# Remainders, epsilon additions and the order behind attention in a one-core attention and gated-step kernel

### What does this kernel compute?

```python
def layernorm(x):
    return (x - mean(x)) / sqrt(var(x) + 1e-5)

def attn(x):                       # x: (1, 2048, 128)
    q, k, v = heads(x @ W_w.T + W_b)        # 16 heads of 64
    p = softmax(q @ k.T * 64 ** -0.5)
    return merge(p @ v) @ out_w.T + out_b

def ffn(z, c0):                    # the scan has one step (x has a leading 1)
    f = sigmoid(z @ wf.T + c0 @ uf.T + bf)
    i = sigmoid(z @ wi.T + c0 @ ui.T + bi)
    g = tanh(z @ wc.T + c0 @ uc.T + bc)
    c = f * c0 + i * g
    return tanh(z @ wo.T + c @ uo.T + bo)

x1 = x + layernorm(attn(layernorm(x)))
y = x1 + layernorm(ffn(layernorm(x1), c0))
```

### Which lines change?

The remainders of steps 0 and 1 are computed by GpSimd instead of VectorE, and VectorE waits for both (`lo_ready` 2) behind its early maxima. The addition of epsilon to the variances moves from GpSimd to VectorE, right behind the moments. The places in `after` are new, the third quarter's `z_norm` and `shift` leave or change place, TensorE's wait for the constants of the second set of values is dropped for the first pair, and the eight small matmuls that turn the denominators become transposes.

```diff
@@ -61,21 +61,22 @@
     in_rounds = {21: (("attn_moments", 0),), 22: (("x1_shifted", 0), ("z_moments", 0)), 23: (("z_norm", 0),),
                  24: (("attn_moments", 1),), 25: (("x1_shifted", 1), ("z_moments", 1)), 26: (("z_norm", 1),),
                  27: (("bias_rows", 0),), 29: (("attn_moments", 2),),
-                 30: (("x1_shifted", 2), ("z_moments", 2), ("shift", 2)), 31: (("z_norm", 2),)}
+                 30: (("x1_shifted", 2), ("z_moments", 2), ("shift", 2))}
 
 
 
     after = (
-        (("gate_i", 0), ("gate_g", 24), ("gate_f", 32), ("h_z", 50), ("mix", 61), ("c", 68), ("h", 88),
-         ("h_moments", 108), ("h_rstd", 122), ("h_norm", 139), ("y", 150)),
-        (("gate_g", 41), ("gate_i", 70), ("mix", 101), ("gate_f", 106), ("h_z", 123), ("c", 132), ("h", 145),
-         ("h_moments", 164), ("h_rstd", 178), ("h_norm", 192), ("y", 211)),
-        (("x1", 20), ("zT", 62), ("z_copy", 69), ("gate_i", 79), ("gate_f", 98), ("gate_g", 115), ("mix", 157),
-         ("h_z", 173), ("c", 176), ("h", 194), ("h_moments", 218), ("h_rstd", 232), ("h_norm", 247), ("y", 258)),
-        (("numerators", -5), ("sums", 9), ("out", 15), ("recips", 16), ("attn", 25), ("attn_moments", 49),
-         ("attn_rstd", 63), ("x1_shifted", 77), ("shift", 88), ("z_moments", 89), ("z_rstd", 102), ("z_norm", 121),
-         ("x1", 133), ("zT", 136), ("z_copy", 144), ("gate_g", 155), ("gate_i", 164), ("mix", 184), ("gate_f", 185),
-         ("c", 203), ("h_z", 204), ("h", 216), ("h_moments", 235), ("h_rstd", 248), ("h_norm", 265), ("y", 276)))
+        (("gate_i", 29), ("gate_g", 38), ("gate_f", 55), ("h_z", 64), ("mix", 66), ("c", 74), ("h", 92),
+         ("h_moments", 114), ("h_rstd", 129), ("h_norm", 146), ("y", 157)),
+        (("gate_i", 0), ("gate_f", 47), ("gate_g", 77), ("mix", 108), ("h_z", 120), ("c", 139), ("h", 148),
+         ("h_moments", 171), ("h_rstd", 186), ("h_norm", 205), ("y", 231)),
+        (("z_norm", 10), ("x1", 15), ("zT", 86), ("z_copy", 88), ("gate_g", 103), ("gate_i", 111), ("gate_f", 133),
+         ("mix", 164), ("c", 184), ("h_z", 185), ("h", 199), ("h_moments", 218), ("h_rstd", 233), ("h_norm", 255),
+         ("y", 266)),
+        (("numerators", -5), ("sums", 9), ("out", 19), ("recips", 21), ("attn", 31), ("attn_moments", 53),
+         ("attn_rstd", 67), ("x1_shifted", 83), ("z_moments", 94), ("z_rstd", 109), ("z_norm", 127), ("zT", 142),
+         ("z_copy", 145), ("gate_g", 159), ("gate_i", 168), ("gate_f", 176), ("mix", 191), ("c", 198), ("shift", 202),
+         ("h_z", 209), ("h", 222), ("x1", 240), ("h_moments", 242), ("h_rstd", 257), ("h_norm", 273), ("y", 284)))
 
     def tail(self):
         items = [(at, c, stage) for c, stages in enumerate(self.after) for stage, at in stages]
@@ -324,10 +325,7 @@
         @block.gpsimd
         def _(pool):
             def rstd_of(kind, c):
-                of, to = (attn_moments, attn_rstd) if kind == ALN else (moments, rstd)
-                pool.wait_ge(moments_ready[kind], c + 1)
-                nc.gpsimd.tensor_scalar(var_eps[:, 4 * c:4 * c + 4], of[:, 4 * c:4 * c + 4, 1], EPS, None,
-                                        ALU.add).then_inc(var_ready[kind], 1)
+                to = attn_rstd if kind == ALN else rstd
                 pool.wait_ge(var_ready[kind], c + 1)
                 nc.gpsimd.tensor_tensor(to[:, 4 * c:4 * c + 4], var_eps[:, 4 * c:4 * c + 4], minus_half[:, :],
                                         ALU.pow).then_inc(rstd_ready[kind], 1)
@@ -402,6 +400,11 @@
                                         ALU.add).then_inc(v_biased, 1)
             for h in range(2):
                 value_lo(0, h)
+
+            for g in range(2):
+                pool.wait_ge(hi_ready, g + 1)
+                nc.gpsimd.tensor_tensor(probs_lo[:, g, :], probs[:, g, :], probs_hi[:, g, :].bitcast(F32),
+                                        ALU.subtract).then_inc(lo_ready, 1)
 
             pool.wait_ge(first_lo, 8)
             pool.wait_ge(vec_in, 16)
@@ -605,6 +608,9 @@
                 for j in range(4):
                     ins = nc.vector.bn_aggr(to[:, 4 * c + j, :], stats[:, 4 * c + j, :])
                 ins.then_inc(moments_ready[kind], 1)
+                ve.wait_ge(moments_ready[kind], c + 1)
+                nc.vector.tensor_scalar(var_eps[:, 4 * c:4 * c + 4], to[:, 4 * c:4 * c + 4, 1], EPS, None,
+                                        ALU.add).then_inc(var_ready[kind], 1)
 
             def normalise(kind, c, dst, src):
                 ve.wait_ge(rstd_ready[kind], c + 1)
@@ -796,8 +802,8 @@
             write_row(0)
             for i in range(plan.early):
                 chunk_of_max(1, i)
-                if i in (3, 5):
-                    lo_step(i // 2 - 1)
+
+            ve.wait_ge(lo_ready, 2)
 
             def k_last(q):
 
@@ -892,7 +898,7 @@
                 p, k = q // R, q // 8
                 if q % R == 0:
                     pe.wait_ge(v_lo, 2 * p + 2)
-                    pe.wait_ge(values_set, 8)
+                    pe.wait_ge(values_set, 4 if p == 0 else 8)
                 if q % 8 == 0 and k > 0:
                     for e in range(2):
                         pe.wait_ge(numer_ready[e], k)
@@ -1092,9 +1098,9 @@
                     pe.wait_ge(last_numer, 2)
                     for j in range(4):
                         for e in range(2):
-                            ins = nc.tensor.matmul(ps[:, SUMS, 2 * j + e:2 * j + e + 1],
-                                                   numer[DH:DH + 1, e * CH + j * P:e * CH + (j + 1) * P],
-                                                   ident[DH:DH + 1, DH:DH + 1], start=True, stop=True)
+                            ins = nc.tensor.transpose(ps[:, SUMS, 2 * j + e:2 * j + e + 1],
+                                                      numer[DH:DH + 1, e * CH + j * P:e * CH + (j + 1) * P],
+                                                      ident[DH:DH + 1, DH:DH + 1])
                     ins.then_inc(sums_full, 1)
                 elif stage == "out":
```

### What did one profiled run look like?

How to read it: one execution, slowest core, us unless ns; L and a number is a source line. 1 busy time by engine, 2 the same in 40 slices (tenths; PEclk the granted TensorE clock), 3 DMA queues, 4 the chain that set the end, 5 groups by cost and what they waited for, 6 DMA issues and landing times.

```text
span 1475.5 us, 31683 instructions
## 1 busy us (share of the span) xinstructions
PE 1456.2 (99%) x12905; PEld 1202.7 (82%) x12905; DVE 1378.0 (93%) x1480; ACT 1162.0 (79%) x1199; POOL 208.7 (14%) x153
## 2 busy tenths in 40 slices
PE   9999999999999999999999999999999999999997
PEld 5687787778878888788987799877997889998765
DVE  8999999999999999999999999999999999999877
ACT  5788788877887878878788788887788878887884
POOL 7000320010200101001200012001010001000233
PEclk9999999999999999999999999999999999999998
DMA  1010222211222220122220222221122221032221
GB/s 49 1 7 4 10 15 9 11 6 12 8 8 11 9 14 5 7 11 9 16 8 4 8 9 16 9 10 5 13 9 9 10 9 6 5 60 11 8 9 29
DMA packets 19361, 17.31 MB, mean 12 GB/s; under 512 B 9936, under 2 KB 15568, under 8 KB 19216
## 3 DMA queue, kind: packets, MB, share of 16 engines
q1 hardware_dynamic: 19216, 15.28, 19.8%
HBM read 5.71 MB, written 1.05 MB: 5 GB/s over the span
## 4 chain that ended last, share of the span: by engine, by line
PE 95%; DVE 3%; issue 1%; POOL 1%; ACT 0%; DVEq 0%; ACTq 0%; POOLq 0%
PE ps L883 47%; PE ps L842 32%; PE ps L926 8%; PE ps L1000 6%; DVE chunk_max L646 1%; PE ps L850 1%; DVE chunk_max L788 1%; DVE xn L613 0%; DVE stats L602 0%; POOL rstd L332 0%; POOL var_eps L329 0%; DVE x_sb L730 0%; DVE xn L763 0%; DVE attn L715 0%; PE ps L1106 0%
## 5 line engine op out<-in xcount | busy, mean ns | idle before, releaser
L670 DVE TENSOR_TENSOR probs_lo<-probs,probs_hi 128x1024 fp32r<-128x1024 f32 x512 | 649.4, 1268 | 66.4 <-ACT probs_hi L468 58.8
L461 ACT ACTIVATE probs<-ps 128x1024 f32<-128x1024 f32 x512 | 525.7, 1027 | 232.0 <-PE ps L842 231.1
L646 DVE TENSOR_REDUCE chunk_max<-ps 128x2 f32<-128x1024 f32 x496 | 603.3, 1217 | 1.9 <-PE ps L926 1.8
L468 ACT CAST probs_hi<-probs 128x1024 fp32r<-128x1024 f32 x512 | 537.4, 1050 | 16.3
L842 PE MATMUL ps<-staged 64*128 64x512 f32 x3072 | 468.9, 396 | 0.9 <-ACT probs L461 0.9
L883 PE MATMUL ps<-probs_hi,values_hi 64*65 64x512 f32 x2040 | 448.6, 395 | 0.5 <-ACT numer L566 0.4
L883 PE MATMUL ps<-probs_lo,values_hi 64*65 64x512 f32 x2040 | 444.9, 390 | 0.0
L883 PE MATMUL ps<-probs_hi,values_lo 64*65 64x512 f32 x2040 | 444.0, 389 | 0.0
L842 PEld LDWEIGHTS ps<-staged 64*128 64x128 f32 x3072 | 323.2, 185 | 51.6 <-ACT probs L461 12.0
L926 PE MATMUL ps<-staged 64*128 64x512 f32 x1024 | 224.7, 393 | 3.6 <-DVE chunk_max L646 2.0
L883 PEld LDWEIGHTS ps<-probs_lo,values_hi 64*65 64x65 f32 x2040 | 181.0, 132 | 56.8
(11 more groups left out here) (117 smaller groups left out, 586.4 us busy)
## 6 DMA issues: line engine op xcount, KB each, us to landing
recip<-recip SPq DMA_DIRECT2D x31, 256.0 KB, 11.1
wp<-in_w_pair_dram SPq DMA_DIRECT2D x8, 257.0 KB, 2.7
x_first<-in_x_dram SPq DMA_DIRECT2D x4, 256.0 KB, 3.8
out_dram<-xn SPq DMA_DIRECT2D x4, 256.0 KB, 2.3
ffn<-in_w_ffn_dram SPq DMA_DIRECT2D x1, 832.0 KB, 14.3
wo<-in_w_out_dram SPq DMA_DIRECT2D x8, 64.0 KB, 1.8
max_rows<-minus_max SPq DMA_DIRECT2D x32, 4.0 KB
sums<-numer SPq DMA_DIRECT2D x31, 4.0 KB, 2.0
```

Source lines behind the costliest of these rows:

```text
L461: nc.scalar.activation(probs[:, g % 2, :].rearrange("p (b c) -> p b c", c=CH), ps[:, SC:SC + 2, :], ACT.Exp, scale=SCALE).then_inc(probs_r ...
L468: nc.scalar.copy(probs_hi[:, g % 4, :], probs[:, g % 2, :]).then_inc(hi_ready, 1)
L646: nc.vector.tensor_reduce(chunk_max[:, k % 2, :, t, c], ps[:, a:a + 2, :], AX.X, ALU.max).then_inc(aux_free, 2)
L670: nc.vector.tensor_tensor(probs_lo[:, g % 4, :], probs[:, g % 2, :], probs_hi[:, g % 4, :].bitcast(F32), ALU.subtract).then_inc(lo_ready, 1)
```

### What were the times without the change?

| what | value |
|---|---|
| time, median of 3 runs | 1477.16 us (1476.42 to 1477.48) |
| the profiled execution's own time | 1477.3 us |
| its span in the trace | 1475.5 us |
| TensorE (PE) busy | 1456.2 us, 99% |
| VectorE (DVE) busy | 1378.0 us, 93% |
| ScalarE (ACT) busy | 1162.0 us, 79% |
| GpSimd (POOL) busy | 208.7 us, 14% |
| chain that ended last | PE 95%, DVE 3%, issue 1%, POOL 1% |

### What did the forecast say?

TensorE was taken to bound the middle, VectorE and the hops to GpSimd the two ends. Gains of 1.9 + 2.3 (2.6 minus 0.3) + 0.3 = 4.5 us took 1477.2 to 1472.7 us, range 1470.2 to 1475.6.

### Faster or slower?

New time over old: 0.9966, so close to no change.

The changed kernel takes 1471.47 us (median of 7 runs, 1471.21 to 1472.76) against 1477.07 us (7 runs, 1476.35 to 1477.48): ratio 0.9966, 95% interval 0.9954 to 0.9978. The medians differ by 5.6 us, the means, by which the ratio goes, by 5.0 us. The profiled execution took 1472.76 us with a span of 1469.5 us, 6.0 us under the span before. That trace of the kernel before is one of its longer executions: 45 others, run beside the experiments, had spans of 1474.1 to 1476.3 us with a median of 1474.7, 5.3 us above the changed kernel's median span of 1469.4.

The account below looks back on a forecast made before the run.

Parts of the forecast that it names:

- Ahead of attention: Before attention's steady part: taking both 1.22 us remainders off VectorE starts the first weighted sums 1.9 us earlier, all kept.
- The copy of the last heads: Behind attention: VectorE copies the heads near 1440.9, before normalising the third quarter; output product starts near 1442.6, 1.4 us earlier.
- that of the sums: Ahead of the output product: the denominators' 1.94 us should about halve as transposes, an estimate from half the records.
- Epsilon on VectorE: Addition of epsilon leaves GpSimd (0.57 us in one hop) for a VectorE operation put at 0.15 us.
- three hops: On the last quarter's chain: three hops to GpSimd shortened by about 0.4 us each, 1.2 us together.
- the small operations that VectorE gains: In the last quarter: VectorE has little idle time and gains about 0.6 us of small operations, counted as minus 0.3 us.
- The 0.3 us expected of the same move at the kernel's start: At the first normalisation: the hops there, with epsilon off GpSimd, counted as 0.3 us.

### Why was the prediction right, and which step in it was wrong?

The forecast was 4.5 us less, 1472.7 us; measured are 5.6 us less by the medians, 1471.47 us, and 6.0 us less between the spans of the two traces. The main cause is that VectorE, in two places, had work of low urgency ahead of something TensorE waited for. Ahead of attention, taking two remainders out from between the maxima brought 2.10 us. Behind it, copying the last heads before normalising the third quarter, together with shorter sums of the denominators, brought the output product 1.84 us forward and kept it at full clock, where it took 0.92 us less. A further 1.20 us came on VectorE behind that product.

**Ahead of attention: right.** The forecast said that two remainders of 1.22 us stand between the early maxima, that GpSimd ends them just in time, and that 1.9 us reach the end. GpSimd ended them at 43.22 us, and VectorE its last early maximum at 43.65. From the reduction of the row maxima to the next projection the kernel took 14.30 us before, 12.20 us changed, and again 14.30 us with the start alone put back (1473.65 us in all). The 512 steps then took 1394.3 us before and after, with TensorE busy 99% of the time, so the 2.1 us were kept, as far as the 0.8 us by which those steps vary from trace to trace can tell. Part of the start is a wait that the forecast did not name: TensorE no longer waits for the constants of the second set of values, which are now written 1.0 us behind the first weighted sum (45.25 against 44.27 us). It was put back only together with the remainders.

**The copy of the last heads: right in place, too small in size.** The forecast had the output product start 1.4 us earlier because VectorE copies the heads ahead of the third quarter's normalisation, and because the denominators take less time. It started 1.84 us earlier (3.37 us behind the last weighted sum before, 1.53 now). The term that was too small is that of the sums: they were put at half of 1.94 us and took 0.65 us as transposes. Matmuls there, with all else new, lengthened the tail (from the last weighted sum to VectorE's end) by 1.29 us. Moving that one normalisation back ahead of the copy, with all else new, lengthened the tail by 3.17 us, to 1474.73 us in all. The 3.17 us are of a trace in which the clock fell too; the shorter executions of that kernel lie 1.5 to 2.3 us above the changed one. The parts don't simply add up to the 3.95 us made behind attention: with the old order the short sums only end in a longer wait for the copy.

**The clock: not seen.** The forecast priced the pause ahead of the output product at its own length. In the kernel before, TensorE's granted clock fell to 0.50 at 1444.0, after a pause of 0.48 us, and stayed there until about 1447.4; the product took 2.07 us at half clock and 1.15 us at full clock in the changed kernel. So in these traces the product alone cost 0.92 us more. With the normalisation put back the clock fell as well, and the work behind the product took 1.54 us longer, with VectorE waiting 1.7 us for the gates. With the old sums in the new order (1.94 us of them, no pause) it did not fall. The Trainium skill, TensorE: Matmul & The Clock Gate, Part 1, describes a gate with two levels that follows how busy TensorE was; the 0.50 and 1.00 of these rows agree. How much of the 5.6 us is the clock's over many executions stays open: those of the kernel before with a mean granted clock of 0.999 have spans of 1474.1 to 1475.3 us, and those with 0.997 have 1474.3 to 1476.1.

**Epsilon on VectorE: wrong.** The forecast credited three hops to GpSimd on the last quarter's chain with 0.4 us each, 1.2 us together, less 0.3 us for the small operations that VectorE gains. Put back on GpSimd alone, the addition made the tail 0.52 us shorter (27.68 us against 28.20), and the kernel took 1471.52 us, the same within its interval. Three things were missed. First, GpSimd is held up by VectorE's `mix`, a multiplication with two inputs in SBUF that is issued right behind the moments: the addition took 0.57 us there (0.23 us where VectorE had no such instruction), and when the addition is gone it is the power that waits and takes 1.38 us. With `mix` and `c` (the gates' element-wise steps) moved away the power took 1.01 us after the same idle time. So the first hop, from the moments to the residual sum, became 0.12 us shorter and not 0.4. Second, VectorE pays about 0.2 us for each addition (0.49 us from the start of the last aggregations to the next instruction, against 0.29 us without it). Third, the hops were priced in the old order and credited in the new one. In the old order VectorE stood idle 2.2 us for GpSimd behind the output product, and there the stretch was 0.74 us shorter with the addition on VectorE; the new order had already filled that time with other work. The Trainium skill, SBUF — State Buffer, Who interferes with whom, says that a VectorE instruction with two SBUF inputs contends with a GpSimd instruction that reads SBUF; these runs agree, with 1.38 against 1.01 us. The 0.3 us expected of the same move at the kernel's start came to 0.06 us (7.91 to 7.85 us from VectorE's first instruction to the first maximum).

**The rest of the order: put at nothing.** The forecast took from the new places only the earlier copy. From the first scaled addition to VectorE's end the kernel took 26.57 us before and 24.85 us with the new order and epsilon on GpSimd. These 1.7 us are idle time of VectorE: it was idle for 2.86 us there before, 2.2 us of it waiting for GpSimd, and for 1.13 us then. No wait for TensorE or for the gates is listed for VectorE in that stretch of the kernel before, so the half clock shows no part in it. Which of the new places fill the idle time stays open; they were not tried one by one.

So the sum came out near the time partly by luck, because errors ran against each other: epsilon was credited with 1.2 us net and cost 0.5 us in the tail, while the shorter sums (0.4 us), the clock (0.9 us) and the rest of the order (1.7 us) gave what was not counted.

### What carries over to other kernels?

In an engine's own order, look for a stage that waits for a third engine and stands ahead of a copy or an eviction that TensorE waits for: swapping the two was worth about 2 us here, and 3.17 us of a tail of some 30 us where the clock fell with it. A head start in front of a long stretch that one engine fills is kept, so a 2 us gain ahead of 1394 us of full TensorE is still there at the end. Price a shorter hop in the new order and not in the old one: it is worth no more than the idle time that the waiting engine still has there. And moving a small operation off GpSimd gives little while VectorE's next instruction reads two operands from SBUF: read the duration of the GpSimd instruction that is left beside what VectorE does at that moment.

### What did the runs show of the hardware that was not expected?

- A pause of 0.48 us behind 1.94 us of one-column products went with a fall of TensorE's granted clock to 0.50, from 1444.0 to about 1447.4; in another kernel the same 1.94 us with no pause did not. Pauses of 1.63 and 1.58 us were followed by the fall in two more kernels, once within the output product (1.71 us long) and once behind it (1.16 us). Each is one trace.
- Eight fp32 transposes of one row by 128 took 0.65 us and 8 records, the same as matmuls with a 1x1 identity 1.94 us and 16 records, both at a granted clock of 1.00.
- VectorE's subtraction of 128x1024 from two SBUF operands took 2.57 us when it was issued 0.42 us behind GpSimd's copy of 1.91 us, where the median of all such subtractions of the changed kernel is 1.23 us. The maxima, which read PSUM alone, took 1.18 us each beside GpSimd's two subtractions, as without them. The Trainium skill, SBUF — State Buffer, Who interferes with whom, says that the order of issue decides which of the two blocks, and that on this chip the reduction never contends; both agree with these rows. The long subtraction shows no cost in the 512 steps, 1394.28 us against 1394.29.
